# GpSimd makes the early tables, rotation sums and output stores; ScalarE copies transposed probabilities before it swaps a finished tile

## The edit

VectorE weighs the first four chunks (before: two), and their order among VectorE's and ScalarE's early work is other. In the attention steps GpSimd adds the two products of a rotated tile for the tiles finished before step 96 (before: VectorE), and issues the stores of the attention output of the first two blocks (before: SyncE). VectorE adds the rest. ScalarE copies the transposed probabilities ahead of the swap of a finished tile. Tiles of the first 100 steps are placed a little closer together: tokens come in groups of 512, the halo being the first; the last Q tile of the second group ends at step 92 (before 97), that of the third at 96 (before 102), and the first K tile of the fourth group at 104 (before 105). The tables of the fourth group are loaded 3 steps after the last Q tile of the second group (before: of the third), so at step 95 (before 105). The first two weight slices wait for other transfers, the turning of rows begins at step 101 (before 92), and two 1 MB loads of turned rows go out at step 237 (before 230) and at step 257 (before 250).

```diff
@@ -73,9 +73,9 @@
 def stream_segments():
 
     seg = [(0, 4, q_tiles(0, 0)[2:]), (4, 14, q_tiles(0, 1))]
-    seg += [(14 + 14.3 * (j - 2), 14 + 14.3 * (j - 1), q_tiles(0, j)) for j in range(2, 8)]
-    seg += [(46, 58, v_tiles(3, 0)), (82, 87, v_tiles(4, 0)), (87, 93, v_tiles(3, 1)),
-            (93, 98, v_tiles(4, 1))]
+    seg += [(14 + 13.7 * (j - 2), 14 + 13.7 * (j - 1), q_tiles(0, j)) for j in range(2, 8)]
+    seg += [(46, 58, v_tiles(3, 0)), (83, 88, v_tiles(4, 0)), (91, 95, v_tiles(3, 1)),
+            (95, 101, v_tiles(4, 1))]
     seg += [(103, 119, k_tiles(0) + k_tiles(1)), (119, 127.5, q_tiles(1, 0))]
     seg += [(127.5, 138, q_tiles(1, 1))]
     seg += [(138 + 15 * (j - 2), 138 + 15 * (j - 1), q_tiles(1, j)) for j in range(2, 8)]
@@ -212,7 +212,8 @@
         assert _n < NRING or DONE_AT[_t] + 2 > 4 * (_n - NRING) + 3, (TILES[_t], DONE_AT[_t])
 
 
-TURN_AT = 92
+BY_POOL = 96
+TURN_AT = 101
 LN_BASE = {ch: 10 * (ch - NPRO) for ch in range(NPRO, 20)}
 
 
@@ -553,10 +554,10 @@
     y_done = sem("y_done")
 
     def xn2_ready(eng, ch):
-        if ch < 2:
+        if ch < 4:
             eng.wait_ge(early_xn2_done, ch + 1)
         else:
-            eng.wait_ge(xn2_done, ch - 1)
+            eng.wait_ge(xn2_done, ch - 3)
 
     def after(t):
         kind, g, j = TILES[t]
@@ -872,7 +873,10 @@
             if ch == 0:
                 v.wait_ge(lnw_landed, 16)
             v.wait_ge(z_done, ch + 1)
-            v.tensor_tensor(xn2_sb[ch][:], x_buf(ch), lnwb[:], ALU.mult).then_inc(early_xn2_done, 1)
+            if ch >= 2:
+                v.wait_ge(tp_done, 2 * (ch - 1))
+            v.tensor_tensor(xn2_sb[ch % 2][:], x_buf(ch), lnwb[:],
+                            ALU.mult).then_inc(early_xn2_done, 1)
 
         def cosine(t):
             kind, g, j = TILES[t]
@@ -887,6 +891,7 @@
         def rotated(t):
             kind, g, j = TILES[t]
             r = prior(t, "K", "Q")
+            v.wait_ge(rot_done, r)
             if kind == "K":
                 dst = kT[:, j, 512 * g:512 * (g + 1)]
             else:
@@ -971,11 +976,15 @@
                 rotated(turned[ch - 9])
             if ch >= 8:
                 cosine(turned[ch - 8])
-            if 1 <= ch <= NPRO:
-                for hf in range(2):
-                    normed(ch - 1, hf)
-                if ch - 1 < 2:
-                    early_weigh(ch - 1)
+            if ch < 2:
+                done = [ch]
+            else:
+                done = [ch - 1] if 2 < ch <= NPRO else []
+            for e in done:
+                normed(e, 0)
+                normed(e, 1)
+                if e < 4:
+                    early_weigh(e)
         for r in range(7, len(turned)):
             rotated(turned[r - 1])
             cosine(turned[r])
@@ -991,7 +1000,7 @@
                 elif TILES[t][0] in "KQ":
                     cosine(t)
             for t in finished(n - 2):
-                if TILES[t][0] in "KQ":
+                if TILES[t][0] in "KQ" and DONE_AT[t] >= BY_POOL:
                     rotated(t)
             for ch in ln_at(n, 0):
                 stats_a(ch)
@@ -1311,14 +1320,17 @@
 
         tail = TILE["K", 2, 0]
         for ch in range(NPRO + 3):
-            if ch in (2, 3):
-                xT_evict(ch - 2, 0)
-                xT_evict(ch - 2, 1)
+            if ch in (1, 2):
+                xT_evict(ch - 1, 0)
+                xT_evict(ch - 1, 1)
+            if ch == 4:
+                xT_evict(2, 0)
+                xT_evict(2, 1)
             if ch < NPRO:
                 ln_scalars(ch)
             if 4 <= ch < NPRO:
                 early_xn(ch)
-            if 4 <= ch < NPRO + 2:
+            if 5 <= ch < NPRO + 2:
                 xT_evict(ch - 2, 0)
                 xT_evict(ch - 2, 1)
             if ch >= 3:
@@ -1334,10 +1346,10 @@
                 exponent(n - 1)
             if 0 <= n - 5 < NS and (n - 5) % 4 == 3:
                 head_evict(n - 5)
+            if 0 <= n - 3 < NS:
+                pT_evict(n - 3)
             for t in finished(n - 1):
                 tile_evict(t)
-            if 0 <= n - 3 < NS:
-                pT_evict(n - 3)
             for ch in ln_at(n, 2):
                 ln_scalars(ch)
 
@@ -1464,12 +1476,6 @@
             sp.dma_start(out=xn2T[g % 4][:, :, 128 * c:128 * (c + 1)], in_=xn2_sb[ch % 2][:],
                          transpose=True).then_inc(xn2T_landed[ch % 2], 16)
 
-        def store_out(task):
-            b, h = task_block(task), task_head(task)
-            sp.wait_ge(out_evicted, task + 1)
-            sp.dma_start(out=out_dram[b][:, 512 * h:512 * (h + 1)], in_=out_stage(task)
-                         ).then_inc(out_stored[task % 3], 16)
-
         def load_out(b, part):
             if part == 0 and b == 0:
                 sp.wait_ge(tile_done, TILE["Q", 2, 15] + 1)
@@ -1484,7 +1490,7 @@
 
             kh, th = ((1, 0), (0, 0), (1, 1), (0, 1))[i]
             if i == 0:
-                sp.wait_ge(xn2_done, NCH - 2)
+                sp.wait_ge(xn2_done, NCH - 4)
                 for b in range(2):
                     sp.wait_ge(xn_stored[b], 16 * 8)
             else:
@@ -1546,10 +1552,9 @@
             for ch in ln_at(n, -4):
                 if ch >= 14:
                     load_x(ch)
-            if 0 <= n - 6 < 128 and (n - 6) % 4 == 3:
-                store_out((n - 6) // 4)
+            if n == DONE_AT[TILE["Q", 1, 15]] + 3:
+                load_rope(3)
             if n == DONE_AT[TILE["Q", 2, 15]] + 3:
-                load_rope(3)
                 load_rope(4)
                 load_out(0, 0)
                 load_out(1, 0)
@@ -1564,10 +1569,12 @@
             if n == LATE + 2:
                 sp.wait_ge(tile_done, TILE["Q", 4, 15] + 1)
                 load_turned(2, 1, 1)
+            if n == LATE + 9:
                 load_turned(3, 5, 0)
             if n == DONE_AT[TILE["O", 0, 15]] + 1:
                 sp.wait_ge(tile_done, TILE["O", 0, 15] + 1)
                 load_turned(0, 6, 3)
+            if n == NS + 1:
                 load_turned(1, 4, 2)
 
         def hid_rows(t, p, h):
@@ -1694,7 +1701,7 @@
             cols = slice(D // parts * part, D // parts * (part + 1))
             if part == 0:
                 gp.wait_ge(z_done, ch + 1)
-                if ch == 2:
+                if ch == 4:
                     gp.wait_ge(lnw_landed, 16)
                 if ch < NPRO + 2:
                     gp.wait_ge(tp_done, 2 * (ch - 1))
@@ -1712,6 +1719,26 @@
             gp.wait_ge(swapped, r + 1)
             gp.tensor_tensor(qsw[r % 2][:], qsw[r % 2][:], ropes[g % 2][:],
                              ALU.mult).then_inc(sinmul_done, 1)
+
+        def rotated(t):
+            kind, g, j = TILES[t]
+            r = prior(t, "K", "Q")
+            if kind == "K":
+                dst = kT[:, j, 512 * g:512 * (g + 1)]
+            else:
+                task = task_of(g - 1, j)
+                dst = qring[:, task % NRING, :]
+                if task >= NRING:
+                    gp.wait_ge(score_done, 4 * (task - NRING) + 4)
+            gp.wait_ge(sinmul_done, r + 1)
+            gp.wait_ge(cosmul_done, r + 1)
+            gp.tensor_tensor(dst, t3_sb[r % 2][:], qsw[r % 2][:], ALU.add).then_inc(rot_done, 1)
+
+        def store_out(task):
+            b, h = task_block(task), task_head(task)
+            gp.wait_ge(out_evicted, task + 1)
+            gp.dma_start(out=out_dram[b][:, 512 * h:512 * (h + 1)], in_=out_stage(task)
+                         ).then_inc(out_stored[task % 3], 16)
 
         def load_left(u):
             kind, p, c, j = UNITS[u]
@@ -1731,16 +1758,16 @@
                          ).then_inc(wr_landed[u % 3], 16)
 
         gp.dma_start(out=idn_sb[:], in_=idn_in).then_inc(idn_landed, 16)
-        gp.wait_ge(x_landed[0], 16)
+        gp.wait_ge(lnw_landed, 16)
         load_slice(0)
-        gp.wait_ge(lnw_landed, 16)
+        gp.wait_ge(x_landed[1], 16)
         load_slice(1)
         turned = [t for t in range(len(AHEAD)) if TILES[t][0] in "KQ"]
         for ch in range(2, NPRO + 2):
             if ch < 4:
                 gp.wait_ge(x_landed[ch], 16)
                 load_slice(ch)
-            if ch < NPRO:
+            if 4 <= ch < NPRO:
                 weigh(ch, 0, 2)
                 weigh(ch, 1, 2)
             if ch >= 7:
@@ -1755,6 +1782,11 @@
                     sine(t)
             for t in finished(n - 1):
                 slices_behind(t)
+            for t in finished(n - 1):
+                if TILES[t][0] in "KQ" and DONE_AT[t] < BY_POOL:
+                    rotated(t)
+            if 0 <= n - 6 < 128 and (n - 6) % 4 == 3:
+                store_out((n - 6) // 4)
             for ch in ln_at(n, 7):
                 weigh(ch, 0, 4)
                 weigh(ch, 1, 4)
```

## What the kernel has to compute

```python
xn = _layernorm(x, axis=-1)
# attention, on xn
xn2 = xn * jax.lax.rsqrt(jnp.mean(xn * xn, axis=-1, keepdims=True) + EPS) * ln_w
q, k, v = (xn2 @ wq), (xn2 @ wk), (xn2 @ wv)
q = _rotate(q, cos, sin); k = _rotate(k, cos, sin)
scores = jnp.einsum('bhnqd,bhnkd->bhnqk', qb, kb) * scale   # 512 queries against 1024 keys, banded
attn = jax.nn.softmax(jnp.where(valid, scores, min), axis=-1)
s = jnp.einsum('bhnqk,bhnkd->bhnqd', attn, vb) @ wo
# feed-forward, on xn
gate = jax.nn.silu((xn @ w_gate) * s_gate)
g = _silu(((gate * ((xn @ w_up) * s_up)) @ w_down) * s_down)
return x + s * g
```

## Where the time went without the edit

| What | Value |
|---|---|
| time before, median of 3 runs | 3331.78 us (3315.92 to 3873.98) |
| the profiled execution's own time | 3317.79 us |
| its span on the slowest core | 3316.2 us (cores: 3301.5 to 3316.2) |
| TensorE busy (matmuls) | 3182.8 us, 96% |
| VectorE busy | 2289.4 us, 69% |
| ScalarE busy | 958.6 us, 29% |
| GpSimd busy | 574.8 us, 17% |
| granted TensorE clock, mean of the slowest core | 0.990 |

### One profiled run, no edit

How to read it: one execution, slowest core, us unless ns; L and a number is a source line. 1 busy time by engine, 2 the same in 40 slices (tenths; PEclk the granted TensorE clock), 3 DMA queues, 4 the chain that set the end, 5 groups by cost and what they waited for, 6 DMA issues and landing times.

```text
span 3316.2 us, 54563 instructions; the slowest of 8 cores (3301.5 to 3316.2 us)
## 1 busy us (share of the span) xinstructions
PE 3182.8 (96%) x17536; PEld 1576.3 (48%) x17536; DVE 2289.4 (69%) x3406; ACT 958.6 (29%) x1690; POOL 574.8 (17%) x501
## 2 busy tenths in 40 slices
PE   4988889998999999999999999999999999999997
PEld 3545655655544444444444444444444444444443
DVE  5499757766567665776666677788657766666777
ACT  3577768776311111110110111122111101101111
POOL 3433212110000000003002101223100030021025
PEclk9999999999999999999999999999999999999998
DMA  8445555335452232225224326767422252243257
GB/s 232 122 107 121 103 125 125 66 73 122 125 165 86 89 127 102 89 88 184 85 90 153 127 90 165 255 241 262 159 101 89 90 183 85 90 154 126 90 192 277
DMA packets 119201, 443.70 MB, mean 134 GB/s; under 512 B 57872, under 2 KB 62224, under 8 KB 69648
## 3 DMA queue, kind: packets, MB, share of 16 engines
q0 software_dynamic: 33552, 243.32, 24.5%
q1 hardware_dynamic: 85376, 196.90, 18.6%
HBM read 285.02 MB, written 83.89 MB: 111 GB/s over the span
## 4 chain that ended last, share of the span: by engine, by line
PE 88%; DMA 4%; issue 3%; DVE 3%; ACT 2%; POOL 1%; SPq 0%; DVEq 0%; POOLq 0%; ACTq 0%
PE bk L705 71%; PE pj L615 9%; PE ptp L650 2%; PE pv L668 2%; DMA xn2T<-x 1%; PE pj L606 1%; PE scw L634 1%; DMA acc<-acc_scr 1%; DMA s_scr<-srow 1%; DVE sc L912 1%; ACT pt L1293 1%; PE pje L615 1%; PE pje L606 0%; DMA ropesb<-ropes 0%; DMA wring<-wo 0%
## 5 line engine op out<-in xcount | busy, mean ns | idle before, releaser
L705 PE MATMUL bk<-xb,wqd 128*128 128x512 bf16 x3072 | 704.5, 379 | 0.0
L1364 ACT ACTIVATE dh<-bk 128x512 f32<-128x512 f32 x200 | 119.5, 597 | 1330.8 <-PE bk L705 1330.8
L705 PE MATMUL bk<-xb,wp 128*128 128x512 bf16 x2048 | 483.8, 379 | 0.0
L705 PEld LDWEIGHTS bk<-xb,wqd 128*128 128x128 bf16 x3072 | 300.6, 98 | 362.4
L705 PE MATMUL bk<-xb,wr 128*128 128x512 bf16 x2048 | 464.2, 379 | 0.0
L615 PE MATMUL pj<-xn2T,wring 128*128 128x512 bf16 x1728 | 413.7, 384 | 19.0 <-DVE srow L908 9.1
L705 PE MATMUL bk<-fb,wqd 128*128 128x512 bf16 x1536 | 354.0, 380 | 7.4 <-DVE acc L1086 7.4
L705 PEld LDWEIGHTS bk<-xb,wr 128*128 128x128 bf16 x2048 | 200.4, 98 | 241.6
L705 PEld LDWEIGHTS bk<-xb,wp 128*128 128x128 bf16 x2048 | 200.4, 98 | 241.6
L1730 POOL DMA_DIRECT2D wr<-wgu x128 | 68.6, 536 | 1311.8 <-PE bk L705 1291.2
L912 DVE TENSOR_REDUCE sc<-scw 128x1 f32<-128x640 f32 x256 | 209.4, 818 | 115.2 <-PE scw L640 114.2
(11 more groups left out here) (120 smaller groups left out, 3718.3 us busy)
## 6 DMA issues: line engine op xcount, KB each, us to landing
wr<-wgu POOLq DMA_DIRECT2D x128, 1024.0 KB, 5.4
wr<-wd POOLq DMA_DIRECT2D x64, 1024.0 KB, 5.8
acc_scr<-acc SPq DMA_DIRECT2D x32, 1024.0 KB, 5.8
acc<-acc_scr SPq DMA_DIRECT2D x32, 1024.0 KB, 9.2
wring<-wq POOLq DMA_DIRECT2D x16, 1024.0 KB, 11.1
y<-acc SPq DMA_DIRECT2D x16, 1024.0 KB, 4.8
x<-x SPq DMA_DIRECT2D x14, 1024.0 KB, 7.2
xn_scr<-xn SPq DMA_DIRECT2D x16, 512.0 KB, 4.9
```

The source lines that it names most:

```text
L705: ins = pe.matmul(ps[:], left[:, k, :], right(u, blk, k), start=(start and k == 0), stop=(k == 7), skip_group_check=True)
L1364: s.activation(dh[u % 3][:, 0, :], x_bank(u)[:], AF.Copy, bias=0.0, scale=1.0).then_inc(x1_done, 1)
```

## Measured

About level: a run takes 0.44% more time than it did.

The kernel became slightly slower: the ratio to the kernel before is 1.0044, 95% interval 1.0022 to 1.0065, about 15 us. The profiled execution took 3337.10 us (before 3317.79), its slowest core 3335.3 us; four undisturbed times lie between 3325.6 and 3337.3 us. The forecast was 3290 us (3268 to 3316).

What follows compares the result with a forecast made beforehand. No engine was taken as full in attention: TensorE's idle time came from order, while DMA limited the start. Gains of 15 + 7 + 4 + 2 + 1 = 29 us off 3317.8 gave 3289; predicted 3290 us, 8 in 10 between 3268 and 3316.

Steps and rivals of the forecast that it cites:

- I expect some 15 of the 35.6 us back: Attention stage: TensorE idles 35.6 of 280 us from order; copy ahead of swaps and sums on GpSimd return some 15.
- The sums on GpSimd: Attention stage: VectorE loses about 30 rotation sums of 0.68 us, 20 us; GpSimd takes them at about 1.27 us each.
- The tables: Fourth group's table load, 15.7 us in the chain, goes out at step 95, first use ends at step 104: 7 us back.
- The late loads: End of attention, 9.1 us wait for a free output row: one 1 MB load leaves, another goes later: 4 us back.
- The start: First two chunks, TensorE waits 32.9 us, DMA-limited: VectorE's weighing and later slices give 2 to 3 us, 2 in the sum.
- The clock: Two stalled stretches, clock granted at 0.86: less idle time lifts it, 1 us back.
- The rival named in the forecast: GpSimd's single queue delays rotated tiles by over a microsecond each, some 60 tiles: 3355 us; slower by over 2%: 3%.

## Looking back

### Why the prediction was wrong

The forecast was 29 us faster (3290 us), in five terms; the kernel became about 15 us slower. Two losses outweigh the gains: TensorE stands still for up to 33.1 us near step 112, on the slowest core most, since four transposing transfers start later than before, and the first 96 attention steps take 13.2 us longer, 10 to 12 us of it because of the copy that now stands ahead of the swaps.

**Main cause: the later start of the turning of rows, a term that the forecast did not have.** The turning is four transposing transfers of 1 MB. The change starts it at step 101 (before 92), two steps behind a table load and two 1 MB loads from the output scratch. On the slowest core the first transposing transfer then took 64.7 us, the DMA engines moved 41 GB/s, and TensorE stood still for 33.1 us in the middle of five transposes. The depth differs by core: in the profiled execution three cores had no such hole, on five the longest piece was 5.7 to 33.1 us, and the metric takes the slowest. On each of these five a piece of 4.9 to 33.1 us that no semaphore ended was over 2.3 to 2.7 us after a packet of one of the two queues named "instruction" began, the packet ahead of it having begun 21 to 55 us earlier: TensorE most likely lacked its own next instructions, though no row names the engine that a packet is for. With the turning put back to step 92 and nothing else changed, the transfer landed in 18.3 us, no piece of over 4.3 us was left in the attention steps, and the kernel took 3314.6 and 3316.7 us instead of 3325.6 to 3337.3. So the start at step 101 is shown to be the cause; that it acts by meeting these loads is argued, as no run moved the loads alone. I had read the moved start as a mere shift because no row of before named the turning. The kernel before has a like meeting in its second turning (step 108), where the transfer took 24.6 to 26.8 us and TensorE had only the wait for the tables, 6 to 9 us. On the slowest core of the kernel after, the table load and both output loads had landed 18 us ahead of the hole. Why the one stays mild and the other does not was not settled. GpSimd's stores are not needed for it: with them back on SyncE four cores still had holes of 12.6 to 16.7 us.

**"I expect some 15 of the 35.6 us back" from the copy ahead of the swaps and the sums on GpSimd: this step failed, with the wrong sign.** Steps 0 to 96 grew from 257.9 to 271.1 us. The wait for the copy did fall (26.0 to 2.2 us), but I counted a wait of TensorE as gain without asking what the engine in front would do later. The swap comes 0.7 us later, VectorE, the fullest of the other engines (233.9 of 280 us) and in order, waits for it at the cosine product: on core 0 22.0 us in all, before 4.2. Putting only the copy back gave 260.6 us for these steps and VectorE's wait went back to 4.2 us; making only this change to the kernel before gave 269.6 us and a time of 3334 us. So 10 to 12 us of loss stand on this one order.

**The sums on GpSimd were mis-sized.** They were priced as 20 us off VectorE. What they took away, they largely gave back: VectorE's scaling of the probabilities, 0.39 us undisturbed, took up to 6.19 us where GpSimd ran one instruction after another. With all sums on VectorE the scaling cost 17.3 us less and the sums 27.1 us, and steps 0 to 96 took 272.2 us instead of 271.1: the move is worth 1 us there. With the copy put back as well, its worth was not measured.

**The output stores on GpSimd had no price in the sum, except in the rival.** With only these stores back on SyncE steps 0 to 96 took 263.4 us, 7.7 us less, while the same scaling took 59.3 us in all instead of 69.2. No run put back both the stores and the copy; their 7.7 and 10.5 us are together more than the 13.2 us lost, so they are not simply added.

**The tables: right.** 7 us forecast; stretch 104 to 110 fell from 26.2 to 16.7 us, 9.5 us, and the wait of 7.9 us is gone.

**The late loads: right, too small.** 4 us forecast; steps 228 to 255 fell from 79.2 to 70.1 us, 9 us, and the 9.1 us wait for a free output row is gone.

**The start: missed, small.** 2 us forecast; step 0 begins at 161.8 us instead of 161.0. The first chunks come earlier (wait 25.0 us instead of 32.9), but a wait of up to 11.2 us for a weighed chunk and 6.1 us for the later weight slice take it back.

**The clock.** 1 us forecast. It was granted at 1.00 in 784 to 820 us, before at 0.86; the window of the hole shows 0.56, and the mean of the slowest core is 0.986, before 0.990. So this term was not gained.

**The rival named in the forecast** (GpSimd's queue delays the rotated tile, over some 60 tiles, 3355 us; only 29 or 30 got their sum on GpSimd) is not what happened: TensorE's wait for a rotated tile at the scores is 0.6 us in all, as before. GpSimd did harm by what it kept VectorE from doing.

With the turning at step 92 and the copy behind the swaps, the rest of the change is a gain: ratio 0.9963 (0.9950 to 0.9975), 3305 us in the median.

### What to carry to other kernels

Before an engine's work is reordered to end one wait, look at who else waits for what is pushed back, above all an in-order engine that is nearly full: its standing time costs every later step, while TensorE's wait may only have been slack. Work moved to GpSimd is priced with what its runs of instructions do to VectorE's bf16 scaling, not only by what it takes off VectorE. And a moved start of a large or transposing transfer is a change of its own: list what else is in flight then, and compare the cores, since the slowest one sets the time.

### What the runs showed of the hardware

**A transposing transfer beside others can nearly stop a core.** 1 MB took 6.5 us where little else was in flight (kernel after, core 1, median of its second and third turning), 18.3 us beside a weight slice and stores (turning at step 92, core 5), 24.6 to 26.8 us beside weight slices, table and output loads in the kernel before, and 27.9 to 70.0 us over the cores of the kernel after; on core 5 there, the DMA engines had a busy share of 1.10 and moved 41 GB/s. The Trainium skill, page "SBUF — State Buffer", section "Who interferes with whom", says that "DMA never contends with a compute engine". For an engine's data no run here speaks against it; yet TensorE stood still for 33.1 us between instructions that wait for nothing. The instruction queues started no packet for 47.1 us, until 10 us before it went on, and queue q8, the one of the two that brings 16 KB at a time, none for 55.1 us. With the stores on SyncE too, all four cores with a hole went on 2.2 to 2.6 us after a packet of q8 began; with the turning at step 92 the longest gap of q8 was 18.1 us and no core had a hole. That TensorE's own instructions were late is thus well supported; it is not shown outright, as no row names the engine that a packet is for.

**VectorE's bf16 scaling and a run of GpSimd instructions.** Core 0 of the kernel after (timeline: start, length, what):

```profile
239.35 1.27 POOL L1735 TENSOR_TENSOR qring<-t,qsw 128x512 bf16<-128x512 f32 x1
...
240.12 6.19 DVE L924 TENSOR_SCALAR p<-p,sc 128x640 bf16<-128x640 bf16 x1
240.57 3.70 POOL L1710 TENSOR_TENSOR xn<-x,lnwb 128x512 bf16<-128x512 f32 x3
244.22 0.60 POOL L1740 DMA_DIRECT2D out_scr<-srow  x1
244.84 1.27 POOL L1710 TENSOR_TENSOR xn<-x,lnwb 128x512 bf16<-128x512 f32 x1
...
247.59 0.39 DVE L924 TENSOR_SCALAR p<-p,sc 128x640 bf16<-128x640 bf16 x1 [0.48 <-DVE sc L922]
```

The same instruction takes 0.39 us in the median and 6.19 us here. It ends as GpSimd's sum, four weighing pieces and the store between them are through. Such waits are not new, only longer: the longest scaling took 3.98 us in the kernel before. The Trainium skill, same page and section, has the two engines share one pair of SBUF ports as an exclusive lock that is held for the whole instruction, with `tensor_scalar` among the operations that can take it. By that rule VectorE would wait for the one instruction that holds the pair, here the sum, which had 0.50 us left. The trace agrees that it waits at all, and shows a wait through a whole run of GpSimd instructions, over ten times as long.
